# Audio tower on eight cores: frames loaded once by rows and turned by TensorE, the fold's roots one element wide

**Trace summary.** How to read it: one execution, slowest core, us unless ns; L and a number is a source line. 1 busy time by engine, 2 the same in 40 slices (tenths; PEclk the granted TensorE clock), 3 DMA queues, 4 the chain that set the end, 5 groups by cost and what they waited for, 6 DMA issues and landing times.

```text
span 103.5 us, 2021 instructions; the slowest of 8 cores (101.8 to 103.5 us)
## 1 busy us (share of the span) xinstructions
PE 91.8 (89%) x705; PEld 63.2 (61%) x705; DVE 73.0 (70%) x163; ACT 53.3 (52%) x87; POOL 39.2 (38%) x72
## 2 busy tenths in 40 slices
PE   6999999199999952699999999899988999999990
PEld 1424677075666621494887878695744776757890
DVE  1066299999589999559468639959896797486331
ACT  1533699901448707543652469749837906464000
POOL 7104069102242979520061696505330324354000
PEclk9999999966999999555999999999999999999999
DMA  3799999999993004901999899920292000000222
GB/s 70 188 258 289 314 308 227 290 361 348 338 328 116 0 0 82 317 12 25 232 212 274 286 349 252 321 88 0 27 302 83 9 0 0 0 0 6 89 109 93
DMA packets 14262, 17.09 MB, mean 165 GB/s; under 512 B 1094, under 2 KB 12102, under 8 KB 14252
## 3 DMA queue, kind: packets, MB, share of 16 engines
q1 hardware_dynamic: 13958, 16.93, 56.5%
q10 hardware_dynamic: 294, 0.03, 0.2%
HBM read 16.20 MB, written 0.75 MB: 164 GB/s over the span
## 4 chain that ended last, share of the span: by engine, by line
PE 62%; DVE 21%; issue 7%; ACT 4%; POOL 3%; DVEq 0%; ACTq 0%; POOLq 0%
PE wide L342 8%; PE wide L344 7%; PE wide L343 7%; PE unit_bank L565 5%; PE s_bank L342 4%; PE wide L363 4%; PE s_bank L344 3%; PE s_bank L343 3%; PE wide L355 3%; DVE stats L1030 3%; DVE acts L1112 2%; POOL x_stage L935 2%; PE unit_bank L349 2%; PE wide L439 2%; DVE weights L1082 2%
## 5 line engine op out<-in xcount | busy, mean ns | idle before, releaser
L342 PE MATMUL s_bank<-weights,acts 128*128 128x512 f32 (+1 forms) x24 | 11.9, 497 | 2.4 <-DVE weights L1082 2.3
L343 PE MATMUL s_bank<-weights,acts 128*128 128x512 f32 (+1 forms) x24 | 10.6, 443 | 0.0
L344 PE MATMUL s_bank<-weights,acts 128*128 128x512 f32 (+1 forms) x24 | 10.6, 440 | 0.0
L911 POOL TENSOR_TENSOR fold<-moment_x,half 128x6 f32<-128x6 f32 (+1 forms) x3 | 6.1, 2038 | 10.5 <-DVE moment_x L1048 10.5
L342 PE MATMUL wide<-wqkv_hi,hT_hi 128*128 128x384 f32 (+1 forms) x24 | 9.5, 394 | 0.0
L342 PE MATMUL wide<-weights,acts 128*128 128x512 f32 (+2 forms) x24 | 8.9, 372 | 0.0
L343 PE MATMUL wide<-wqkv_lo,hT_hi 128*128 128x384 f32 (+1 forms) x24 | 8.8, 368 | 0.0
L344 PE MATMUL wide<-wqkv_hi,hT_lo 128*128 128x384 f32 (+1 forms) x24 | 8.8, 368 | 0.0
L344 PE MATMUL wide<-weights,acts 128*128 128x512 f32 (+2 forms) x24 | 8.6, 358 | 0.0
L343 PE MATMUL wide<-weights,acts 128*128 128x512 f32 (+2 forms) x24 | 8.6, 357 | 0.0
L923 POOL TENSOR_TENSOR weights<-w_stage,weights 128x512 fp32r<-128x512 f32 x3 | 4.3, 1437 | 9.9 <-ACT weights L684 9.9
(11 more groups left out here) (173 smaller groups left out, 227.3 us busy)
## 6 DMA issues: line engine op xcount, KB each, us to landing
unit_stage<-in_ffn_units SPq DMA_DIRECT2D x2, 1024.0 KB, 13.8
x_stage<-in_ffn_units SPq DMA_DIRECT2D x2, 1024.0 KB, 12.8
row_stage<-in_ffn_units SPq DMA_DIRECT2D x2, 1024.0 KB, 9.6
w_stage<-in_ffn_units SPq DMA_DIRECT2D x2, 1024.0 KB, 8.5
w_stage<-in_W SPq DMA_DIRECT2D x3, 512.0 KB, 9.6
w_stage<-in_Wqkv SPq DMA_DIRECT2D x3, 512.0 KB, 10.7
x_stage<-in_x_turned SPq DMA_DIRECT2D x3, 368.0 KB, 8.5
row_stage<-in_x_rows SPq DMA_DIRECT2D x2, 512.0 KB, 12.2
```

Source lines behind the costliest of these rows:

```text
L342: nc.tensor.matmul(bank, lh, rh, start=first, stop=False)
L343: nc.tensor.matmul(bank, lh, rl, start=False, stop=False)
L344: return nc.tensor.matmul(bank, ll, rh, start=False, stop=last)
L911: nc.gpsimd.tensor_tensor(dst, moment["x"][0:m, j, 2:3].unsqueeze(1).broadcast_to([m, 3, EXTRA]), half[0:m, :].unsqueeze(1).broadcast_to([ ...
```

**Starting point.**

- times of three runs: 112.47, 112.68, 105.28 us
- profiled execution: 105.38 us, span 103.5 us
- spans of the eight cores: 101.8 to 103.5 us
- TensorE matmul: 91.8 us (89%) x705
- VectorE: 73.0 us (70%) x163
- ScalarE: 53.3 us (52%) x87
- GpSimd: 39.2 us (38%) x72
- transfers: 17.09 MB, mean 165 GB/s
- chain that ended last: PE 62%, DVE 21%, issue 7%, ACT 4%, POOL 3%

**Task.**

```python
x = x[:, :23*16, :].reshape(128, 23, 1024)             # 16 frames of 64 make a token
x = layer_norm(x, g1, b1, 1e-6)
h = layer_norm(x @ W + b, g2, b2, 1e-6)                # W is 1024 x 512
n = layernorm(h, 1e-5)                                 # attention: 16 heads of 32, 4 key groups
Q, K, V = rope(n @ Wq + bq), rope(n @ Wk + bk), n @ Wv + bv
h = h + softmax(mask(Q K^T / sqrt(32))) V @ Wo + bo
n = layernorm(h, 1e-5)                                 # FFN whose weights come as 4 bits each
soft = sigmoid(pweight) - sigmoid(nweight)
weight = einsum("oin,n->oi", soft, exps * sigmoid(mask_weight)) * scale
out = h + n @ weight.T + bias(pbias, nbias, bexps, biasscale)
```

**Modification.** The turned copy of the frames is no longer loaded. Each tile's rows are transposed by TensorE in two halves of four 128 x 128 blocks into PSUM banks; VectorE multiplies a half by g1 into a staging half (which shares its memory with probT); ScalarE copies it as the high part and VectorE subtracts for the low part. The rows of the frames are loaded first, between the pieces of W. The fold's root is computed on one element per token by GpSimd, and VectorE copies it to its six places. The bias rows are copied for all 128 partitions instead of 33. On every engine the order of the work is also new: on TensorE tile 0's product runs ahead of tile 1's, on VectorE the gates' arithmetic comes later.

```diff
-X_GROUPS = [(0, 1), (1, 1), (2, 2), (4, 2), (6, 2)]
+W_GROUPS = [(0, 1), (1, 1), (2, 2), (4, 2), (6, 2)]
+HALF = KX // 2
...
-        w_stage, x_stage, row_stage = ...
+        w_stage, q_stage, row_stage = ...
...
+        x_staged = probT[:].rearrange("p i a q -> p i (a q)")
...
+        x_bank = [[unit_bank[:], s_bank[1][:]], [unit_bank[:], wide[:, 0, :]], [wide[:, 1, :], unit_bank[:]]]
...
 # SyncE
-                sp.dma_start(x_raw[:, at:at + n, :], x_turned_in[rows].rearrange("(k p) t -> p k t", p=P)).then_inc(x_here[i], 16)
...
             def load_unit(u):
-                if u == 1:
-                    sp.wait_ge(x_lo_s, KX)
-                elif u == 2:
+                if u == 2:
                     sp.wait_ge(moments["x"], NT)
+                    sp.wait_ge(x_turned, 2 * NT)
...
-            load_frames(0) load_frames(1) load_frames(2) load_frames(3) load_gates() load_tables() load_frames(4) load_b()
-            load_rows(0) load_rows(1) load_rows(2) load_unit(0) load_wqkv(0) load_wqkv(1) load_wqkv(2)
-            load_unit(1) load_unit(2) load_wo() load_unit(3)
+            load_rows(0) load_w(0) load_w(1) load_w(2) load_rows(1) load_w(3) load_w(4) load_rows(2)
+            load_gates() load_tables() load_b() load_wqkv(0) load_wqkv(1) load_unit(0) load_wqkv(2)
+            load_unit(1) load_unit(2) load_unit(3) load_wo()
...
 # TensorE
+            def x_turn(j, i):
+                m = TILES[j][1]
+                pe.wait_ge(ident_set, 1)
+                pe.wait_ge(rows_x_here[j], 16)
+                if (j, i) == (1, 0):
+                    pe.wait_ge(x_scaled, 1)
+                elif (j, i) == (2, 1):
+                    pe.wait_ge(x_scaled, 3)
+                elif j:
+                    pe.wait_ge(bias_hi_s, 1)
+                    pe.wait_ge(bias_lo_s, 1)
+                for k in range(HALF):
+                    at = (i * HALF + k) * P
+                    mm = nc.tensor.transpose(x_bank[j][i][:, k * P:k * P + m], x_rows[0:m, j, at:at + P], ident[0:m, 0:m])
+                mm.then_inc(x_turned, 1)
...
             def x_product(j, k):
...
-                pe.wait_ge(x_lo_s, k + 1)
+                elif j == 1:
+                    pe.wait_ge(x_scaled, 2)
+                pe.wait_ge(x_lo_s, 2 * j + k // HALF + 1)
...
 # ScalarE
-            def x_high(k):
-                act.wait_ge(columns_here, 16)
-                act.wait_ge(x_here[group_of(k)], 16)
-                nc.scalar.activation(x_hi[:, k, 0:TOK], x_raw[:, k, :], ACT.Copy, scale=extra[:, k, 0:1]).then_inc(x_hi_s, 1)
+            def x_high(j, i):
+                act.wait_ge(x_scaled, 2 * j + i + 1)
+                nc.scalar.activation(x_half(x_hi, j, i), scaled_half(j, i), ACT.Copy).then_inc(x_hi_s, 1)
...
-                nc.scalar.activation(bias_r[:], wide[0:Q + 1, 0:2, 0:PART], ACT.Copy).then_inc(bias_hi_s, 1)
+                nc.scalar.activation(bias_r[:], wide[:, 0:2, 0:PART], ACT.Copy).then_inc(bias_hi_s, 1)
...
 # GpSimd
             def fold_roots(j):
...
-                dst = fold[0:m, j, :].rearrange("p (q x) -> p q x", x=Q)[:, 1:, FOLD_AT + 1:FOLD_ROWS]
-                nc.gpsimd.tensor_tensor(dst, moment["x"][0:m, j, 2:3].unsqueeze(1).broadcast_to([m, 3, EXTRA]),
-                                        half[0:m, :].unsqueeze(1).broadcast_to([m, 3, EXTRA]), ALU.pow).then_inc(fold_root, 1)
+                v = moment["x"][0:m, j, :]
+                nc.gpsimd.tensor_tensor(v[:, 4:5], v[:, 2:3], half[0:m, :], ALU.pow).then_inc(fold_pow, 1)
...
 # VectorE
+            def fold_place(j):
+                m = TILES[j][1]
+                dve.wait_ge(fold_pow, j + 1)
+                dst = fold[0:m, j, :].rearrange("p (q x) -> p q x", x=Q)[:, 1:, FOLD_AT + 1:FOLD_ROWS]
+                nc.vector.tensor_copy(dst, moment["x"][0:m, j, 4:5].unsqueeze(1).broadcast_to([m, 3, EXTRA])).then_inc(fold_root, 1)
...
-            def x_low(k):
-                dve.wait_ge(x_hi_s, k + 1)
-                nc.vector.scalar_tensor_tensor(out=x_lo[:, k, 0:TOK], in0=x_raw[:, k, :], scalar=extra[:, k, 0:1],
-                                               in1=x_hi[:, k, 0:TOK].bitcast(F32), op0=ALU.mult, op1=ALU.subtract).then_inc(x_lo_s, 1)
+            def x_scale(j, i):
+                m = TILES[j][1]
+                dve.wait_ge(columns_here, 16)
+                dve.wait_ge(x_turned, 2 * j + i + 1)
+                if 2 * j + i >= 2:
+                    dve.wait_ge(x_hi_s, 2 * j + i - 1)
+                    dve.wait_ge(x_lo_s, 2 * j + i - 1)
+                src = x_bank[j][i].rearrange("p (k t) -> p k t", k=HALF)[:, :, 0:m]
+                g1 = extra[:, i * HALF:(i + 1) * HALF, 0:1].broadcast_to([P, HALF, m])
+                nc.vector.tensor_tensor(scaled_half(j, i), src, g1, ALU.mult).then_inc(x_scaled, 1)
+
+            def x_low(j, i):
+                dve.wait_ge(x_hi_s, 2 * j + i + 1)
+                split_low(x_half(x_lo, j, i), scaled_half(j, i), x_half(x_hi, j, i)).then_inc(x_lo_s, 1)
...
 # the new order, up to the first tile of h (several calls to a line here)
+ TensorE: spread_row(0) spread_row(1) spread_qkv_bias() x_turn(0,0) x_turn(0,1) spread_row(2) x_product(0,0) x_product(0,1)
+  x_turn(1,0) x_turn(1,1) x_product(0,2) fold_turn(0) x_product(0,3..6) x_product(1,0) x_product(1,1) x_turn(2,0)
+  x_product(0,7) x_product(1,2) x_product(1,3) fold_turn(1) x_product(1,4) y_fold(0) turn_angles() x_product(1,5)
+  x_turn(2,1) spread_f_bias() x_product(2,0) x_product(1,6) x_product(1,7) y_fold(1) x_product(2,1..5) x_product(2,7)
+  h_turn(0) x_product(2,6) project(0,0)
+ VectorE: diagonal_bias() extra_low() bias_rows() statistics("x",0) x_scale(0,0) aggregate("x",0) x_scale(0,1) w_low(0)
+  fold_columns(0) x_low(0,0) bias_low() w_low(2) x_low(0,1) fold_place(0) statistics("x",1) x_scale(1,0) w_low(4)
+  aggregate("x",1) x_scale(1,1) fold_columns(1) w_low(6) x_low(1,0) w_low(7) ffn_bias() b_low() x_low(1,1) fold_place(1)
+  coef_low(0) angle_rows() sums_low() x_scale(2,0) statistics("y",0) aggregate("y",0) x_low(2,0) add_eps("y",0)
+  y_centre(0) x_scale(2,1) y_scale(0) coef_low(1) x_low(2,1) statistics("h",0) statistics("y",1) aggregate("h",0)
+  aggregate("y",1) add_eps("h",0) statistics("x",2) y_centre(1) mean_shift("h",0) aggregate("x",2) wqkv_low(0)
+  add_eps("y",1) wqkv_low(1) y_scale(1) h_low(0) statistics("h",1) fold_columns(2) aggregate("h",1) wqkv_low(2)
+  fold_place(2) add_eps("h",1) gates_of_bits()
```

More of the change, by code:

```diff
@@ L113, in audio_tower @@
         wo_raw = w_stage[:, 0:KH * HID].rearrange("p (k n) -> p k n", n=HID)
-        slots = [unit_stage[:], x_stage[:, 0:2 * UNIT], row_stage[:, 0:2 * UNIT], w_stage[:, 2 * UNIT:4 * UNIT]]
+        slots = [unit_stage[:], q_stage[:, 0:2 * UNIT], row_stage[:, 0:2 * UNIT], w_stage[:, 2 * UNIT:4 * UNIT]]
         unit_halves = [s.rearrange("p (g i o) -> p i g o", i=PAIR, o=UNIT_OUT) for s in slots]
@@ L173, in audio_tower @@
         unit_total = [unit_bank[:, i * UNIT_OUT:(i + 1) * UNIT_OUT] for i in range(2)]
-        x_here, w_here = ([sem(f"{n}_here{i}") for i in range(len(X_GROUPS))] for n in ("x", "w"))
+        w_here = [sem(f"w_here{i}") for i in range(len(W_GROUPS))]
         rows_x_here = [sem(f"rows_x_here{j}") for j in range(NT)]
@@ L218, in group_of @@
         def group_of(k):
-            return next(i for i, (at, n) in enumerate(X_GROUPS) if at <= k < at + n)
+            return next(i for i, (at, n) in enumerate(W_GROUPS) if at <= k < at + n)
         def w_split(engine, k):
@@ L247, in chunk_heads, with x_half, scaled_half @@
             return wide[:, :, c * CTOK:(c + 1) * CTOK].rearrange("p s (e q) -> p s e q", q=SEQ)
+        def x_half(t, j, i):
+            return t[:, i * HALF:(i + 1) * HALF, TILES[j][0]:TILES[j][0] + TILES[j][1]]
+        def scaled_half(j, i):
+            return x_staged[:, i, :].rearrange("p (k t) -> p k t", k=HALF)[:, :, 0:TILES[j][1]]
         out_tokens = out.rearrange("b t d -> (b t) d")
@@ L307, in store_tail @@
                 sp.dma_start(out_tokens[t:t + m, cols], h[0:m, TAIL, cols]).then_inc(out_stored, 16)
[L309 to L312, removed]
+            load_rows(0)
+            load_w(0)
+            load_w(1)
+            load_w(2)
+            load_rows(1)
+            load_w(3)
+            load_w(4)
+            load_rows(2)
             load_gates()
             load_tables()
-            load_frames(4)
             load_b()
[L317 to L320, removed]
             load_wqkv(0)
             load_wqkv(1)
+            load_unit(0)
             load_wqkv(2)
@@ L559, in unit_product @@
                 pe.wait_ge(gate_sums_s, PAIR)
-                if u >= 2:
+                if u == 0:
+                    pe.wait_ge(x_scaled, 2 * NT)
+                elif u >= 2:
                     pe.wait_ge(wf_lo_s, u // 2)
@@ L576, in _ @@
             spread_row(1)
+            spread_qkv_bias()
+            x_turn(0, 0)
+            x_turn(0, 1)
             spread_row(2)
-            spread_qkv_bias()
```

(278 more changed lines are left out.)

47 lines of the change are left out of this document (16 added, 31 removed).

**After the run.** The edit cost 7.5% of the run time.

| | before | after |
|---|---|---|
| undisturbed times | 105.28, 105.38 us | 112.92, 113.28, 113.57 us |
| ratio of these | | 1.0753, 95% interval 1.0679 to 1.0827: slower |
| profiled execution: time, span | 105.38, 103.5 us | 112.92, 111.1 us |
| spans of the cores | 101.8 to 103.5 us | 106.3 to 111.1 us |
| VectorE busy | 73.0 us x163 | 78.5 us x170 |

The account below looks back on a forecast made before the run. VectorE was taken to bound the kernel up to the first projection: 2.6 us more work, less 4 us through idle time and 1.7 us of gates' arithmetic, about 3 us off 105.3, so 102.3 us, range 99.5 to 105.8.

Parts of the forecast that it names:

- the forecast's sum: Up to the first projection: 2.6 us more VectorE work, less 4 and 1.7 us, about 3 us earlier.
- VectorE holds the front, neither TensorE nor the transfers: Up to the first projection, VectorE sets the pace; 1.47 MB less transfer, 4 to 5 us, counts only through VectorE starting earlier.
- The frames' statistics and first scalings run in the 3.9 us in which VectorE was idle, and 4 us more work is done by 30 us: From 5 to 15 us, first two tiles' statistics and first scalings fill VectorE's idle time: something like 4 us gained.
- 2.6 us more of VectorE work: VectorE loses eight low parts, 6.2 us; gains six scalings and six low parts, 8.3 us, and three copies, some 0.5 us.
- The gates' arithmetic moves behind: 1.7 us: Gates' arithmetic on VectorE, 29.96 to 31.71 us, moves behind the tail of the first token tile: 1.7 us earlier.
- The middle and end follow: Later stages take over the front's shift, being TensorE work with free transfer slots; no size of their own.
- The strongest way to the other side: Turned halves share one bank and staging pair; two open hand-offs give about 108 us; slower by over 2%: chance 0.15.

**Why the prediction failed: VectorE set the pace, and its idle time could not be used.**

The prediction was 102.3 us, faster by 3 us; the change measured slower by 7.5% (interval 6.8 to 8.3%), 113.3 against 105.3 us. The main cause: up to the first turned tile of h the kernel goes at VectorE's pace, and there the change gave it 3.3 us more work (30.67 to 33.94 us) and 1.8 us more idle time (9.84 to 11.67 us), so that this tile's low part starts 5.1 us later (45.6 against 40.5 us, means of the cores) and most of what follows with it. With the first 15 us reordered, VectorE's scaling of the frames left out and the order of the later stages put back, but the transposes, their banks and the new loads in place, the kernel took 105.5 us (104.9 and 106.1), where the one before took 106.1. In the terms of the forecast's sum, at that tile: some 4.9 us more VectorE work where 2.6 were counted, 1.6 us moved behind it where 1.7 were, and 1.8 us more idle time where 4 us less had been counted.

Point by point:

- "VectorE holds the front, neither TensorE nor the transfers": right for the bulk of the transfers and for TensorE's load. 1.5 MB less to transfer (4.9 to 5.5 us at 274 to 306 GB/s, a little more than the 4 to 5 us stated) bought no time that a run shows. The 24 transposes took 0.95 to 1.06 us for four in the first four groups and 0.60 us in the last two, where 0.60 us was estimated for all, and were no burden: with them in and the scaling out, the gap was closed. But the start hung on two small transfers and on the order around them.
- "The frames' statistics and first scalings run in the 3.9 us in which VectorE was idle, and 4 us more work is done by 30 us": this is the step that failed, by sign. On the slowest core VectorE did 5.2 us of work between 5 and 15 us where it had done 6.1, and by 30 us it had done 19.1 us where it had done 20.4 before (means of the cores). An engine takes its instructions in order, and first in VectorE's order stood the diagonal of the projections' bias, whose 3 KB input landed at 7.7 us; TensorE had that bias ahead of the first transposes as well. The rows of the frames were there at about 5 us. The diff showed this order. The g1 for the scalings landed only at 6.3 to 7.5 us as well. Moving the frames ahead of the bias, and some splits with them, took 3.8 us off (113.1 to 109.3 us; 3.4 us when each is set against the kernel before on its own chip).
- "2.6 us more of VectorE work": the counted terms were near and one was missing. Scalings and low parts of the frames took 7.7 us for 8.3 estimated, in place of 6.05, the net 1.6 us. But the five low parts of W went from 3.0 to 4.7 us (one of them took 2.44 us on seven of the eight cores), the fold's three-element columns from 0.17 to 1.03 and the FFN bias's small steps from 1.36 to 1.85 us, since they now fell beside GpSimd's subtractions and fills: about 3.1 us more, with no instruction added. Part of this had only moved: before the change GpSimd had lengthened two of the eight low parts of the frames on most cores (1.2 to 1.6 us instead of 0.60), some 1.7 us of the 6.05. So the frames' own work is some 3.1 us more and the lengthening some 1.6 us more. That it is GpSimd that lengthens them is read from the timelines (the short ones end with its instruction, the long subtraction 0.6 us behind it), and not from a run in which GpSimd alone was changed. The run that reordered the front had 1.8 us of VectorE work less, most of it here, so part of its 3.8 us belongs to this point.
- "The gates' arithmetic moves behind: 1.7 us": it did (1.6 us), and the tail scaling of the second tile of y (0.75 us) moved ahead, which the sum left out.
- "The middle and end follow": right as a direction, and so it made things worse. With the old later order on the new front, 46.0 us at the low part of the first tile (5.5 late) became 113.1 us at the end (6.6 above the kernel before beside it). Between that tile and Wo's product another 0.6 to 1.5 us is lost in every run with the new front; this was not looked into. The cores also end further apart: 6.6 us later on average, 7.6 us on the slowest.
- The strongest way to the other side, open hand-offs through the shared staging, was not it either: behind its first instruction VectorE waited 2.3 us in all up to that tile on the slowest core, 1.86 of it once, for the first transposes. The price it named, 108 us, was short, as it counted hand-offs and not the start or GpSimd.

Beside GpSimd's 24 small copies it was the other way round: four such subtractions of VectorE kept 0.67 to 0.71 us, and the copies took 6.5 us instead of 4.1.

The new order in the later stages was a suspect at first. With the old one put back on the changed kernel the time was 113.1 us, 6.6 us above the kernel before on that chip, so some 1.4 of the 8.0 us may be the order's, as far as a comparison between chips tells. The same new order on the kernel before cost 3.9 us (110.3 against 106.5 us, one time each). With the front repaired it may therefore cost time again; no run shows it, as the kernel of 105.5 us had the old one. And two waits that stood out on the chain, ScalarE for Wo's transfer and TensorE for the last chunk's values, gave no clear gain when they were shortened or moved (112.7 and 114.1 us).

**What to carry to other kernels.**

When an engine sets the pace of a stage, count idle time as usable only after reading what its order puts first and when that input lands: taking a 3 KB bias from the head of the order, with the splits behind it rearranged, gave 3.4 to 3.8 us here, while no run shows a gain from 1.5 MB less to transfer. Price work moved to VectorE with what GpSimd does at that moment, not with its duration in a quiet place. And a wait on the chain is a suspect only; the marks of each stage on all cores, before and after, show where the delay begins.

**What was not expected of the hardware.**

- A VectorE instruction can be held for the whole of a GpSimd one: three elements per partition took 1.24 us beside a 1.27 us GpSimd subtraction (0.17 us otherwise), and a 128x512 subtraction with both inputs in SBUF took 2.44 us beside two (0.68 us otherwise). GpSimd's 24 small copies, in turn, took 6.5 us there and 4.1 us before.
- The small transfer of the projections' biases (3 KB) took 5.9 us from issue to landing in the kernel after and 4.4 us before, the 24 KB of columns 5.0 and 3.3 us; over the cores, VectorE's first use of the bias came at 7.8 to 9.8 us against 6.2 to 8.6. The transfers in front of them had changed from turned columns to whole rows of the frames; whether that is the reason was not tried.
